# Turning the queries and keys of the 8-wide heads through PE as float32r instead of float32

### Which function is being tuned?

```python
x = x + L0_attn(layernorm(x))          # 16 heads of 8, no mask
x = x + L0_ffn(layernorm(x))           # 128 -> 512 relu -> 128
x = x + L1_attn(layernorm(x))          # 16 heads of 8, rotary, causal
x = x + L1_ffn(layernorm(x))           # two local-attention layers, 8 heads of 64, window 64

def _L0_attn_ref(x, Wq, Wk, Wv, Wu):
    q = (x @ Wq.T).reshape(B, S, H, hd).transpose(0, 2, 1, 3)
    k = (x @ Wk.T).reshape(B, S, H, hd).transpose(0, 2, 1, 3)
    v = (x @ Wv.T).reshape(B, S, H, hd).transpose(0, 2, 1, 3)
    scores = jnp.einsum('bhqd,bhkd->bhqk', q, k) / jnp.sqrt(jnp.float32(D))
    attn = jax.nn.softmax(scores, axis=-1)
    out = jnp.einsum('bhqk,bhkd->bhqd', attn, v)
```

### Which lines change?

For `turn_q` and `turn_k` the output bank, the source and the identity are named float32r by a bitcast; before, all three are float32. The bits in memory are the same, the source values were already written as float32r, and `ident_r` is the float32r tile of which `ident` is the float32 view. Nothing else differs; the number and order of instructions stay.

```diff
@@ -1159,8 +1159,8 @@
                     for e in range(2):
                         g = 2 * u.part + e
                         for t in range(TT):
-                            last = turn(tile(u)[:, e * SEQ + t * P:e * SEQ + (t + 1) * P],
-                                        src[:, k, t, 4 * g:4 * g + 4, :].rearrange("p h c -> p (h c)"), ident)
+                            last = turn(tile(u)[:, e * SEQ + t * P:e * SEQ + (t + 1) * P].bitcast(f32r),
+                                        src[:, k, t, 4 * g:4 * g + 4, :].rearrange("p h c -> p (h c)").bitcast(f32r), ident_r[:])
                     last.then_inc(has_filled(u), 1)
```

### What does the profiler show before the change?

How to read it: one execution, slowest core, us unless ns; L and a number is a source line. 1 busy time by engine, 2 the same in 40 slices (tenths; PEclk the granted TensorE clock), 3 DMA queues, 4 the chain that set the end, 5 groups by cost and what they waited for, 6 DMA issues and landing times.

```text
span 2838.1 us, 65708 instructions
## 1 busy us (share of the span) xinstructions
PE 2641.5 (93%) x24177; PEld 1855.2 (65%) x24177; DVE 2053.0 (72%) x5312; ACT 2165.7 (76%) x6016; POOL 1551.0 (55%) x1749
## 2 busy tenths in 40 slices
PE   6888999999999999999999999999999999999998
PEld 4555666666666666666666766666676666666666
DVE  3556777787777787777777777777777777776653
ACT  2356788888878888887888888878888887887763
POOL 1135565566556556655655565566556555655652
PEclk9999999999999999999999999999999999999999
DMA  2000000000000000000000000000000000000010
GB/s 85 5 12 12 15 23 20 19 20 23 24 16 23 20 24 15 23 24 16 23 20 24 15 23 24 16 23 21 22 16 23 24 19 20 23 22 12 20 30 14
DMA packets 57333, 60.74 MB, mean 21 GB/s; under 512 B 25226, under 2 KB 47540, under 8 KB 57012
## 3 DMA queue, kind: packets, MB, share of 16 engines
q1 hardware_dynamic: 57012, 56.53, 7.3%
HBM read 45.51 MB, written 6.82 MB: 18 GB/s over the span
## 4 chain that ended last, share of the span: by engine, by line
PE 40%; ACT 36%; DVE 14%; POOL 5%; issue 4%; DMA 1%; SPq 0%; POOLq 0%; DVEq 0%; ACTq 0%
ACT probs L844 9%; DVE negmax L986 7%; ACT rawP L876 6%; PE bank L1275 5%; ACT P L876 5%; PE bank L1357 4%; PE bank L1191 3%; ACT P L860 3%; PE bank L1349 3%; PE bank L1238 3%; PE bank L1162 3%; PE bank L1373 3%; PE bank L1287 2%; PE bank L1260 2%; PE bank L1216 2%
## 5 line engine op out<-in xcount | busy, mean ns | idle before, releaser
L986 DVE TENSOR_REDUCE negmax<-bank 128x2 f32<-128x512 f32 (+1 forms) x896 | 554.0, 683 | 79.9 <-PE bank L1191 52.9
L844 ACT ACTIVATE probs<-bank 128x512 f32<-128x512 f32 (+1 forms) x1024 | 476.9, 562 | 107.3 <-PE bank L1216 104.7
L718 POOL TENSOR_TENSOR veps<-moments,eps_tile 128x2 f32<-128x2 f32 x192 | 37.4, 195 | 845.5 <-DVE moments L939 845.5
L1275 PE MATMUL bank<-wqkv_sb,hS 128*128 128x512 f32 x768 | 397.7, 614 | 15.3 <-ACT hS L810 9.8
L773 POOL TENSOR_TENSOR rn<-ss_kept,minus_half 128x16 f32<-128x16 f32 x128 | 371.9, 2905 | 5.7 <-DVE ss_kept L1053 5.7
L740 POOL TENSOR_SCALAR_AFFINE_SELECT probs<-probs 128x256 f32<-128x256 f32 x512 | 198.9, 413 | 155.3 <-ACT probs L844 155.0
L1238 PE MATMUL bank<-probs,V 128*32 128x256 f32 (+1 forms) x4096 | 246.8, 358 | 17.9 <-ACT probs L844 13.5
L1073 DVE TENSOR_REDUCE negmax<-bank 128x2 f32<-128x384 f32 (+1 forms) x384 | 206.0, 592 | 76.8 <-PE bank L1313 74.8
L1039 DVE TENSOR_REDUCE ss<-P 128x8 f32<-128x512 f32 x256 | 173.1, 676 | 78.7 <-ACT P L860 76.5
L761 POOL TENSOR_TENSOR rawA<-rawA,rope_sb 128x512 f32<-128x512 f32 x128 | 165.0, 1289 | 106.1 <-DVE feed_h L955 73.7
L761 POOL TENSOR_TENSOR rawB<-rawB,rope_sb 128x512 f32<-128x512 f32 x128 | 176.2, 1376 | 85.2 <-ACT rawB L863 84.1
(11 more groups left out here) (144 smaller groups left out, 6845.6 us busy)
## 6 DMA issues: line engine op xcount, KB each, us to landing
kT<-recip_kept SPq DMA_DIRECT2D x128, 256.0 KB, 3.9
xin<-x SPq DMA_DIRECT2D x32, 128.0 KB, 2.1
qT<-maxima_kept SPq DMA_DIRECT2D x256, 8.0 KB
out<-xout SPq DMA_DIRECT2D x32, 128.0 KB, 2.1
feed_h<-YB SPq DMA_DIRECT2D x64, 63.5 KB
maxima_kept<-parted_T SPq DMA_DIRECT2D x64, 32.0 KB, 3.0
wqkv_sb<-wqkv SPq DMA_DIRECT2D x1, 1536.0 KB
recip_kept<-recip_T SPq DMA_DIRECT2D x64, 8.0 KB
```

The lines of the kernel that those rows point to most:

```text
L844: nc.scalar.activation(dst, src, ACT.Exp, scale=SCALE0 if k == ATTN0 else SCALE1)\
L986: nc.vector.reduce_max(negmax[:, k, t, head:head + 4 * many - 3:4], tile(u, e)[:, :].rearrange("p (h k) -> p h k", h=many), AX.X, negate=T ...
L1275: mm(tile(u)[:], hS[:, l, t * P:(t + 1) * P], wqkv2_sb[:, l, m * INNER:(m + 1) * INNER], start=True, stop=True).then_inc(has_filled(u), 1)
```

### What were the times without the change?

| | |
|---|---|
| median of 3 runs | 2841.86 us (2841.58 to 2842.53) |
| profiled execution | 2839.8 us, its span 2838.1 us |
| PE busy | 2641.5 us, 93% |
| PE weight loads | 1855.2 us, 65% |
| ScalarE (ACT) | 2165.7 us, 76% |
| VectorE (DVE) | 2053.0 us, 72% |
| GpSimd (POOL) | 1551.0 us, 55% |
| granted TensorE clock | 0.998 of full speed |

### Did it help?

Run time stayed within half a per cent, down by 0.19%.

The kernel after takes 2836.24 us (median of 20 runs, 2834.2 to 2839.9), the kernel before 2841.86 us (20 runs, 2840.1 to 2845.82): ratio 0.9981, 95% interval 0.9975 to 0.9987. That is 5.6 us less.

What follows compares the result with a forecast made beforehand. PE, in exchange with ScalarE and VectorE, was taken as the bound. Of 27 us less PE work, 20 us lie on the chain and half is lost to waits: about 10 us gained, 2831 us, range 2812 to 2843.

Steps and rivals of the forecast that it cites:

- The new pace of a turn: Turns of queries and keys on PE: 109 ns each falls to near 83, between 57 and 109; 27 us less PE work.
- a slower weight load of float32r: PE turns: float32r fillers' weight load shows 193 ns, the turn's 142; the 51 ns more could become the new limit.
- the 128 streamed columns: PE turns: streaming 128 identity columns sets the pace, about 0.85 ns a column, not the weight load; float32r streams at 0.45.
- float32r weights that load slower: PE turns: load at the fillers' slower rate, not hidden; 30 ns more a turn, half felt, about 2853 us; slower 0.08.
- a turning mode that streams both types alike: PE turns: both types stream alike and nothing moves; called the likelier miss; chance within 0.2% is 0.32.
- The share that reaches the end: Of 27 us, 85 of 112 us lie on the chain: 20 us; half lost to ACT and DVE waits: about 10 us gained.
- a gain over 0.2%: Whole kernel: time falls by more than 0.2%, given chance 0.6; about 10 us gained, 2831 us.
- the class to which it gave 0.32: Whole kernel: time stays within 0.2% of the kernel before, chance 0.32.
- PE busy for 93% of the span: Whole kernel: PE's busy share, with fixed instruction order, taken to show PE as bound in exchange with ScalarE and VectorE.

### Why the direction was right and the gain about half of the forecast

**The main cause.** The change makes each of 1,024 turns about 30 ns cheaper for PE, 31 us in all, but the kernel gains only 5.6 us (2841.86 to 2836.24), because the turned banks are copied out by ScalarE and in one of the two attentions ScalarE's row of work was just as long as PE's. In the attention without rotary embedding the score matmuls started 4.89 us after a fixed ScalarE instruction both before and after: PE came earlier and waited 0.21 us for ScalarE's copy into `kT`. All of the gain that stands out of the noise comes from the rotary attention's 512 turns: with those alone in float32r the kernel took 2836.57 us, with the other 512 alone 2840.76 us, where the kernel before took 2841.92 us beside them. And when ScalarE's copies in the attention without rotary embedding were cut to half their columns, the kernel with float32 turns did not move (2840.80 us), while the one with float32r turns fell to 2827.22 us: the change was then worth 13.6 us. The stretch of 4.89 us stayed at 4.89 with shorter turns alone and with shorter copies alone, and fell to 4.62 us with both.

**The new pace of a turn: right, by luck in its size.** The forecast put the turn between 57 and 109 ns, near 83, which is no more than the middle of the two. Neighbouring weight loads of turns now stand 85 ns apart (110 before), and all turns together take PE 31 us less, where 27 us was forecast. The reason given for a pace above 57 ns, a slower weight load of float32r, did not show: the load stayed at 140 ns.

**What sets the pace: the two rivals fell, the rest is open.** The forecast took the 128 streamed columns, and not the weight load, for what sets the pace, and named two ways to gain nothing or lose: float32r weights that load slower, and a turning mode that streams both types alike. The weight load of a turn stayed at 140 ns (142 before) while that of the fillers, float32r matmuls that only fill PE's time, shows 194 ns, and the pace did fall. That fits the forecast's reading. What keeps the turn at 85 ns, above the 57 ns that 128 columns take in the fillers (25 of them with 512 columns in 5.70 us), was not tried.

**The share that reaches the end: mis-sized, and here the forecast failed.** It took the turns' share of the chain of waits (3.0% of the span, about 85 of their 112 us) for the part on the path, and then halved the 20 us for waits on ScalarE and VectorE: 10 us, 0.38 of PE's saving. Measured: 5.6 of 31 us, 18%. The fault is in the way of counting. The chain names one path, and at the turns of the attention without rotary embedding it named PE. But ScalarE's copy of the turned keys ended 0.15 us ahead of the matmuls that need it, and after the change, when they do wait for it, they start 0.14 us behind its end. So ScalarE's path was as long as PE's, and none of PE's saving there could count.

Counted wait by wait from the trace before, the gain comes out nearer. The 512 turns of the attention without rotary embedding are worth nothing. Of the 16 turns of a sequence in the rotary attention, the first four are worth nothing either, as PE already stood idle for 0.15 us behind them until a ScalarE copy was over. The other twelve bring 0.3 us, but the next matmuls need a multiply of VectorE that ended 0.26 us ahead of them, and they can start 0.05 us behind it: at most 0.21 us a sequence can count. Over 32 sequences that is an estimate of 6.7 us, where 5.6 us was measured. The new pace (85 ns) and the 0.14 and 0.05 us are from the trace after; the rest stood in the trace before.

**The size of the effect against 0.2%.** The forecast gave 0.6 to a gain over 0.2%; the measured ratio is 0.9981 (0.9975 to 0.9987), just inside 0.2%, so the medians fall into the class to which it gave 0.32. The time of 2836.24 us lies in the range of 2812 to 2843 us, which also holds the time before.

**How busy PE looks.** The forecast opened with PE busy for 93% of the span. The Trainium skill, "Perfetto Trace Analysis", section "Identifying the Most-Contended Engine", calls matmul busy time a bad measure of how close to its limit the engine is, because matmuls are pipelined. The trace agrees: the mean record of a key turn went from 276 to 269 ns, 7 ns, while its pace fell by 25 ns; and with 93% busy PE the kernel returned 18% of what PE saved.

### What carries over to other kernels?

A PE transpose of values that are already float32r is worth naming float32r throughout (source, identity, bank): the pace of a 128x128 turn here fell from 110 to 85 ns, with no instruction more. Before counting the saving, look at each wait behind the faster work and ask when its other suppliers were done. From the end of a supplier to the start of the instruction that waits for it some time always passed here: 0.14 us from the key copy to the score matmuls, 0.05 us from another ScalarE copy to the turns or from VectorE's multiply to the masks. Where a supplier ends no further ahead than that, the saving is worth nothing until that supplier gets shorter too; where it ends a little further ahead, the saving counts up to the difference. The chain of waits doesn't show such a tie, and a missing wait in the profile doesn't exclude it. A merged row of the timeline can hide a wait inside it as well: here 0.14 us between the fourth and the fifth of eight turns.

### What did the runs show of the hardware?

- In turning mode a float32r source costs the same weight load as a float32 one (140 and 142 ns), although a float32r matmul's 128-column load shows 194 ns.
- The record of a float32r turn that stands right behind a float32 matmul of 512 columns begins while that matmul is still on its way, and is up to 628 ns long where the median is 248 ns. Sums of such records say little; the starts of the instructions behind them do.
- The granted clock fell to 1.2 GHz twice for 6.8 us in the middle of one execution, where PE was busy for most of the time (8.9 and 8.2 of 10 us in the same windows of the kernel before, which kept the full clock), and this execution ended 3.7 us above the median. Its cause was not sought.
